# Swin block: the key mask as one two-tensor multiplication, lowering and exponent by quads

## The edit

The mask of a pair is one `tensor_tensor` of 128x768 in place of three `tensor_scalar` of 128x256; the layouts of `qk_t` and `k_blocks` are reordered so that the operands fit it. The lowering by the row maximum and the exponent are two operations of 128x384 each, one for each quad `e`, and TensorE waits for each quad's probabilities alone. `lowered_ok` and `probs_ok` therefore count two per pair.

```diff
         normed = sb("normed", [128, WIN, 2, PAD])
 
         tokens_t = sb("tokens_t", [128, QUADS, 2 * TOK])
-        qk_t = sb("qk_t", [128, 2, 2, 2, UNITS, TOK])
-        k_blocks = sb("k_blocks", [128, 2, 2, UNITS, HEADS, TOK])
+        qk_t = sb("qk_t", [128, 2, 2, 2, 2, 2 * TOK])
+        k_blocks = sb("k_blocks", [128, 2, 2, 2, 2, HEADS, TOK])
         v_blocks = sb("v_blocks", [128, 2, UNITS, HEADS, 2, MIX])
 
         row_top = sb("row_top", [128, 2, 4 * HEADS])
@@ -348,6 +348,10 @@
             return bank[:, :, :].rearrange("p b (m ut) -> p b m ut", m=2)
 
 
+        def quad_of(rows, p, e):
+            return rows[:, p % 2, :, :].rearrange("p (a e h) t -> p a e h t", a=2, e=2)[:, :, e, :, :]
+
+
         early_variance = [first_small[:, FIRST_STEPS - 1, :], small[:, 7, :]]
 
 
@@ -457,9 +461,11 @@
             def lower(p):
 
                 wait(pool, max_ok, p + 1)
-                wait(pool, probs_ok, p - 1)
-                pool.tensor_tensor(lowered[:, p % 2, :, :], biased[:, p % 2, :, :],
-                                   broadcast(row_top[:, p % 2, :], 2, TOK), ALU.subtract).then_inc(lowered_ok, 1)
+                wait(pool, probs_ok, 2 * (p - 1))
+                for e in range(2):
+                    pool.tensor_tensor(quad_of(lowered, p, e), quad_of(biased, p, e),
+                                       broadcast(row_top[:, p % 2, :].rearrange("p (a e h) -> p a e h", a=2, e=2)[:, :, e, :],
+                                                 3, TOK), ALU.subtract).then_inc(lowered_ok, 1)
 
             front_sums(1)
             front_centre(1)
@@ -532,23 +538,22 @@
 
                 wait(pe, biased_ok, p)
                 for e in range(2):
-                    u = 2 * pair + e
                     at = HEADS * TOK * e
                     for a in range(2):
                         for b in range(2):
                             rows = slice(PAD * a, PAD * a + PAD)
                             mm = pe.matmul(scores_ps[TOK * b:TOK * b + TOK, a, at:at + HEADS * TOK],
-                                           qk_t[rows, part, b, 0, u, :],
-                                           k_blocks[rows, part, b, u, :, :].rearrange("p h t -> p (h t)"),
+                                           qk_t[rows, part, 0, pair, b, TOK * e:TOK * e + TOK],
+                                           k_blocks[rows, part, pair, b, e, :, :].rearrange("p h t -> p (h t)"),
                                            start=True, stop=True)
                 mm.then_inc(scores_mm, 1)
 
 
             def turn_probs(p):
 
-                wait(pe, probs_ok, p + 1)
                 for e in range(2):
 
+                    wait(pe, probs_ok, 2 * p + e + 1)
                     wait(pe, probs_t_ok, 2 * (p - 1) + e + 1)
                     for h in range(HEADS):
                         mm = pe.transpose(probs_t_ps[:, e, 128 * h:128 * h + 128],
@@ -793,8 +798,8 @@
             def qk_out(part):
 
                 wait(act, qk_mm, part + 1)
-                act.activation(qk_t[:, part % 2, :, :, :, :].rearrange("p b m u t -> p b (m u t)"), pair_ps[:, :, :],
-                               ACT.Copy).then_inc(qk_ok, 1)
+                act.activation(qk_t[:, part % 2, :, :, :, :].rearrange("p m r b t -> p b (m r) t"),
+                               pair_ps[:, :, :].rearrange("p b (mr t) -> p b mr t", t=2 * TOK), ACT.Copy).then_inc(qk_ok, 1)
 
 
             def v_out(part):
@@ -812,10 +817,10 @@
 
             def exp(p):
 
-                wait(act, lowered_ok, p + 1)
-                act.activation(probs[:, p % 2, :, :, :, :].rearrange("p e h a t -> p a (e h) t"),
-                               lowered[:, p % 2, :, :].rearrange("p (a eh) t -> p a eh t", a=2), ACT.Exp
-                               ).then_inc(probs_ok, 1)
+                for e in range(2):
+                    wait(act, lowered_ok, 2 * p + e + 1)
+                    act.activation(probs[:, p % 2, e, :, :, :].rearrange("p h a t -> p a h t"),
+                                   quad_of(lowered, p, e), ACT.Exp).then_inc(probs_ok, 1)
 
 
             def tokens2_block_out(half):
@@ -861,10 +866,10 @@
             act.wait_ge(v_blocks_made, 1)
 
             act.wait_ge(first_qk_mm, 1)
-            act.activation(qk_t[:, 0, :, :, 0:2, :].rearrange("p b m u t -> p b m (u t)"),
+            act.activation(qk_t[:, 0, :, 0, :, :].rearrange("p m b t -> p b m t"),
                            qk_of(probs_t_ps)[:, :, :, 0:2 * TOK], ACT.Copy).then_inc(first_qk_ok, 1)
             act.wait_ge(qk_mm, 1)
-            act.activation(qk_t[:, 0, :, :, 2:UNITS, :].rearrange("p b m u t -> p b m (u t)"),
+            act.activation(qk_t[:, 0, :, 1, :, :].rearrange("p m b t -> p b m t"),
                            qk_of(pair_ps)[:, :, :, 2 * TOK:UNITS * TOK], ACT.Copy).then_inc(qk_ok, 1)
 
             act.wait_ge(small_step, 8)
@@ -1025,19 +1030,18 @@
 
             def mask_k(p, ready, count):
                 part, pair = divmod(p % PAIRS, 2)
-                units = slice(2 * pair, 2 * pair + 2)
 
                 wait(dve, ready, count)
-                for h in range(HEADS):
-                    ins = dve.tensor_scalar(k_blocks[:, part, :, units, h, :], qk_t[:, part, :, 1, units, :],
-                                            k_mask[:, h:h + 1], None, ALU.mult)
-                ins.then_inc(k_ok, 1)
+                dve.tensor_tensor(k_blocks[:, part, pair, :, :, :, :].rearrange("p b e h t -> p (b e) h t"),
+                                  broadcast(qk_t[:, part, 1, pair, :, :].rearrange("p b (e t) -> p (b e) t", e=2),
+                                            2, HEADS),
+                                  broadcast(broadcast(k_mask, 1, 4), 3, TOK), ALU.mult).then_inc(k_ok, 1)
 
 
             def top(p):
 
                 wait(dve, scores_mm, p + 1)
-                wait(dve, lowered_ok, p - 1)
+                wait(dve, lowered_ok, 2 * (p - 1))
                 dve.tensor_tensor(biased[:, p % 2, :, :].rearrange("p (ae h) t -> p ae (h t)", h=HEADS),
                                   scores_ps[:, :, 0:2 * HEADS * TOK].rearrange("p a (e n) -> p a e n", e=2),
                                   broadcast(broadcast(pos, 1, 2), 1, 2), ALU.add).then_inc(biased_ok, 1)

```

## What the kernel has to compute

```python
h = layernorm(x, norm1_g, norm1_b)                 # cut into windows of 64 tokens
q, k, v = heads_of(h @ qkv_w + qkv_b)              # 3 heads, 16 channels each
attn = einsum('bhnd,bhmd->bhnm', q * SCALE, k)
attn = softmax(attn + bias[None], axis=-1)         # bias by relative position
out = einsum('bhnm,bhmd->bhnd', attn, v) @ proj_w + proj_b
x = x + out
mlp = gelu(layernorm(x, norm2_g, norm2_b) @ fc1_w + fc1_b) @ fc2_w + fc2_b
return x + mlp
```

## The kernel as it stood

| what | value |
|---|---|
| median of 3 runs | 157.14 us |
| time of the profiled execution | 156.99 us |
| its span, slowest core | 155.2 us |
| VectorE (DVE) busy | 118.4 us, 76% |
| TensorE matmuls (PE) busy | 118.6 us, 76% |
| GpSimd (POOL) busy | 83.7 us, 54% |
| ScalarE (ACT) busy | 80.9 us, 52% |
| exponent, 128x768, ScalarE, 16 times | 845 ns each |
| chain that ended last, VectorE and TensorE | 49% and 33% of the span |
| chain, masked keys (`k_blocks`, L1032) | 21% of the span |

### One profiled run, no edit

One profiled execution on the slowest core, in us unless ns is written; L12 is line 12 of the kernel. 1 busy time (PEld: TensorE's weight loads), 2 busy tenths in 40 slices (PEclk: granted clock), 3 DMA queues, 4 the chain that ended last, 5 costly groups with the idle time before them and its releaser, 6 DMA issues.

```text
span 155.2 us, 4137 instructions; the slowest of 8 cores (147.6 to 155.2 us)
## 1 busy us (share of the span) xinstructions
PE 118.6 (76%) x1682; PEld 93.7 (60%) x1682; DVE 118.4 (76%) x301; ACT 80.9 (52%) x145; POOL 83.7 (54%) x128
## 2 busy tenths in 40 slices
PE   6565965972996974976694996589939979959992
PEld 3144644852685853765673685469737958848881
DVE  5884599999879999989998989996350399726541
ACT  3136274372088544467552386823297358838840
POOL 5347064357586259675369474379886222990000
PEclk9965598699699999999998799955685899999999
DMA  5899000000000000000000000000000001310113
GB/s 118 191 343 334 19 0 0 0 4 0 0 6 0 6 0 0 4 0 6 0 0 4 0 4 0 4 0 0 0 0 4 0 15 42 101 51 4 51 55 101
DMA packets 3346, 5.70 MB, mean 37 GB/s; under 512 B 256, under 2 KB 2688, under 8 KB 3200
## 3 DMA queue, kind: packets, MB, share of 16 engines
q1 hardware_dynamic: 3328, 5.45, 11.7%
HBM read 3.88 MB, written 1.57 MB: 35 GB/s over the span
## 4 chain that ended last, share of the span: by engine, by line
DVE 49%; PE 33%; issue 7%; ACT 4%; POOL 3%; DMA 2%; SPq 0%; DVEq 0%; POOLq 0%; ACTq 0%
DVE k_blocks L1032 21%; DVE biased L1041 8%; PE scores_ps L540 6%; DVE row_top L1046 6%; DVE stats L945 5%; PE probs_t_ps L617 4%; PE scores_ps L608 3%; PE probs_t_ps L554 3%; DVE tokens_both L1070 3%; PE pair_ps L516 2%; PE pair_ps L592 2%; DMA x_in<-x_front 2%; PE scores_ps L602 2%; PE mixed_ps L570 2%; PE single_ps L585 2%
## 5 line engine op out<-in xcount | busy, mean ns | idle before, releaser
L461 POOL TENSOR_TENSOR lowered<-biased,row_top 128x768 f32<-128x768 f32 x16 | 24.1, 1507 | 29.3 <-DVE row_top L1046 29.3
L1032 DVE TENSOR_SCALAR k_blocks<-qk_t,first_weights 128x256 f32<-128x256 f32 x48 | 36.8, 820 | 2.4 <-ACT qk_t L864 2.4
L540 PE MATMUL scores_ps<-k_blocks,qk_t 64*64 64x192 f32 x256 | 16.1, 373 | 22.1 <-DVE k_blocks L1032 22.1
L790 ACT ACTIVATE probs_t<-probs_t_ps 128x384 f32<-128x384 f32 x32 | 14.2, 489 | 27.0 <-PE probs_t_ps L554 26.6
L540 PEld LDWEIGHTS scores_ps<-k_blocks,qk_t 64*64 64x64 f32 x256 | 9.1, 145 | 24.8 <-DVE k_blocks L1032 24.1
L816 ACT ACTIVATE probs<-lowered 128x768 f32<-128x768 f32 x16 | 13.5, 845 | 13.3 <-POOL lowered L461 13.3
L395 POOL TENSOR_TENSOR rstd<-small,minus_half 128x8 f32<-128x8 f32 x12 | 20.0, 1675 | 0.0
L1070 DVE TENSOR_TENSOR tokens_both<-pair_ps,tokens_both 64x512 fp32r<-64x512 f32 x16 | 11.0, 689 | 10.2 <-ACT tokens_both L826 10.0
L1041 DVE TENSOR_TENSOR biased<-scores_ps,other_weights 128x768 f32<-128x768 f32 x16 | 15.3, 954 | 4.2 <-PE scores_ps L540 4.2
L1046 DVE TENSOR_REDUCE row_top<-biased 128x12 f32<-128x768 f32 x16 | 15.3, 954 | 0.6
L554 PE MATMUL probs_t_ps<-first_weights,probs 128*128 128x128 f32 x96 | 15.4, 302 | 0.0
(11 more groups left out here) (101 smaller groups left out, 216.4 us busy)
## 6 DMA issues: line engine op xcount, KB each, us to landing
x<-x_back SPq DMA_DIRECT2D x1, 1536.0 KB, 12.1
out<-x SPq DMA_DIRECT2D x8, 192.0 KB, 2.0
x_in<-x_front SPq DMA_DIRECT2D x3, 384.0 KB, 8.2
other_weights<-other SPq DMA_DIRECT2D x1, 472.0 KB, 7.4
x_in<-x_front SPq DMA_DIRECT2D x2, 192.0 KB, 2.9
first_weights<-first SPq DMA_DIRECT2D x1, 241.5 KB, 5.2
```

Of the source, the lines that this page charges most:

```text
L461: pool.tensor_tensor(lowered[:, p % 2, :, :], biased[:, p % 2, :, :], broadcast(row_top[:, p % 2, :], 2, TOK), ALU.subtract).then_inc(lowe ...
L540: mm = pe.matmul(scores_ps[TOK * b:TOK * b + TOK, a, at:at + HEADS * TOK], qk_t[rows, part, b, 0, u, :], k_blocks[rows, part, b, u, :, :]. ...
L790: act.activation(turned_probs_out(e), turned_probs(e), ACT.Copy).then_inc(probs_t_ok, 1)
L1032: ins = dve.tensor_scalar(k_blocks[:, part, :, units, h, :], qk_t[:, part, :, 1, units, :], k_mask[:, h:h + 1], None, ALU.mult)
```

## A guess before measuring

VectorE was taken to set the pace from about 17 to 102 us; 16 pairs at 0.87 us save 14 us, the split near zero and the end unchanged, giving 143 us, range 138 to 149.

## On the chip

Faster: a run takes 13.0% less time than it did.

The changed kernel takes 135.85 us (median of 4 runs, 135.54 to 136.18), against 157.46 us (4 runs, 155.09 to 157.93) for the kernel before. The ratio is 0.8702 with a 95% interval of 0.8599 to 0.8805: faster by 13%, about 20 us. The ratio is taken over undisturbed runs alone (median 156.1 us before): in some executions the cores of one half of the chip get a lower clock and take a few per cent longer, as cores 0 and 3 do in the profiled execution of the kernel before.

The account below looks back on a forecast made before the run.

Parts of the forecast that it names:

- the mask waits for GpSimd, and that one operation takes 0.96 us: VectorE's masks: part of the 2.3 us a pair is waiting for GpSimd; one operation takes about 0.96 us, saving 1.34 us.
- The step that failed: Pair loop: of 1.34 us saved a pair about 0.87 us arrives, 14 us over 16 pairs, with three engines nearly level.
- the end of the kernel stays as it is: From 105 us on: the change was to leave the time of this part as it was.
- the split into quads adds up to near zero: Split lowering and exponent: GpSimd pays about 0.17 us a pair, ScalarE somewhat more; TensorE gets the first quad 1 us earlier.
- The price of the lowering: GpSimd in the pair loop: one lowering of 1507 ns turns into two of about 839 ns.

## Afterwards

### Why the prediction was right in direction and too small

**What the time came from.** The main cause is that VectorE no longer stands still while GpSimd works. In the kernel before, the three key multiplications of a pair were issued right behind the row maximum, and the same maximum released GpSimd's lowering, which began 0.16 us after the first of them. From then on the second multiplication stood still until the lowering was through. Its own work is some 0.34 us; recorded was 1.56 us. The view of that line in the kernel before (shortest, median, longest, in ns), for all 48 multiplications and for the three of the pair at 64.6 us, beside which a lowering of 1.51 us ran:

```profile
L1032 DVE TENSOR_SCALAR k_blocks<-qk_t,first_weights x48: 340/405/1590, 13.4 to 100.1; 128x256 f32<-128x256 f32 x48
...
L1032 DVE TENSOR_SCALAR k_blocks<-qk_t,first_weights x3: 342/346/1562, 64.6 to 66.4; 128x256 f32<-128x256 f32 x3
```

The mask in one operation starts before the lowering and is done in 0.95 us. Its own work is no shorter: three of the old multiplications, left alone, last 0.87 us together, so what was saved is all waiting. With that mask alone, lowering and exponent left whole, the kernel took 135.4 us. The kernel before took 156.4 us on the same chip. With its three multiplications merely moved ahead of the row maximum it took 139.2 us, and with the new mask cut into three two-tensor operations 163.1 us. In the new layout, with the old three multiplications, it took 151.9 us. So neither the form of instruction nor the layout made the difference. What fits all six kernels is which engine's operation starts first, and whether there is a gap between VectorE's operations into which GpSimd's can get. The Trainium skill, page "SBUF — State Buffer", section "Who interferes with whom", says that VectorE and GpSimd share a pair of SBUF ports, that a VectorE instruction in a two-port mode, which `tensor_scalar` can enter, contends for it, and that whoever issues first has it for the whole instruction while the other "fully blocks"; a VectorE instruction with two inputs in SBUF contends with a GpSimd one that reads SBUF. By that rule the wait turns with the order of issue, and the traces agree: 1.56 us for a multiplication of 0.34 us before, and 2.12 us (the median) for a lowering of 1.47 us with the new mask alone. Whether the old multiplications ran in a two-port mode no trace shows.

**That the mask waits for GpSimd, and that one operation takes 0.96 us** was forecast rightly: the mean was 0.98 us, and the busy time of the masks fell by 21.1 us against 21.4 forecast (36.8 less 15.7).

**The step that failed** is the size of what reaches the end. The forecast let only 0.87 us of the 1.34 us saved in a pair arrive, 14 us in all, because three engines would be nearly level and wait for each other; no row gave the size of that discount. What arrived was 1.22 us a pair. The bias additions of the sixteen pairs mark the loop: from 17.1 to 102.2 us before, from 17.6 to 84.4 us after, so that 15 periods went from 85.1 to 66.8 us, 18.3 us less:

```profile
L1041 DVE TENSOR_TENSOR biased<-scores_ps,other_weights x16: 947/958/958, 17.1 to 102.2; 128x768 f32<-128x768 f32 x16
```

```profile
L1045 DVE TENSOR_TENSOR biased<-scores_ps,other_weights x16: 946/957/959, 17.6 to 84.4; 128x768 f32<-128x768 f32 x16
```

Of the busy time of the masks, 34.9 us lay between these two additions before and 14.2 us after, 20.6 us less, so about 89% of it arrived and not two thirds. The period of a pair went from 5.67 to 4.45 us. From 157.14 us, 18.3 us less is 138.8 us, still inside the range; what took the time below it is the end of the kernel, told next. TensorE's waits by the view of waits, from 20 to 80 us, show that the keys have stopped being the limit, first before, then after:

```profile
PE scores_ps L540 <- DVE k_blocks L1032: 15.0, 10, 3.2
```

```profile
PE scores_ps L545 <- DVE k_blocks L1035: 1.2, 1, 1.2
```

**That the end of the kernel stays as it is** held for its work, but not for the slowest core, and there it missed by 4.3 us, as much as the 14 us for the loop did. From the last bias addition to the end it was 53.0 us before (155.2 less 102.2) and 48.7 us after (133.1 less 84.4). The work there is the same, TensorE's granted clock is not. The busy time of the engines from 104 to 150 us in the kernel before, on its slowest core and then on core 4 of the same execution (clock in the third number from the end):

```profile
104.00:150.00 46.00, 40.35 (x516) 33.70 (x516) 24.72 (x66) 29.23 (x54) 24.40 (x35) 0.84 0.09 27
...
104.00:150.00 46.00, 34.93 (x534) 29.11 (x534) 24.21 (x65) 27.57 (x51) 22.27 (x33) 0.97 0.11 36
```

Core 4, at 0.97, needed 47.4 us for this end (147.6 less 100.2), no more than the changed kernel. Only cores 0 and 3, at 0.84 and 0.85, needed 53 us; the other six took 47.3 to 48.8 us, and the eight of the changed kernel 48.2 to 48.7. So the 22.1 us between the two spans are 18.3 from the loop and 4.3 from the end, where the slowest core's clock was higher, less 0.5 by which the loop began later. The 18.3 us are the change's own: the loop before lasted 84.7 to 85.2 us on all eight cores, whatever their clock. After the change no core ended more than 2.2 us behind another; before, the spread was 7.6 us. Why the clock was lower on some cores of the kernel before is not settled. It is seen in other runs too: in seven later ones of the kernel before, the mean clock of a core lay between 0.878 and 0.952, in the four of the changed kernel between 0.936 and 0.987. So part of the 20 us may come and go with the clock: against 153.72 us, the shortest time of the kernel before, the changed kernel is 17.9 us faster.

**That the split into quads adds up to near zero** was right beside the new mask: 135.4 us without it and 135.85 us with it, in runs that overlap. The reason given for it, about 1 us earlier for the first quad against dearer work, was not tested. With the old masks the split shortened the loop from 85.1 to 80.5 us, as a lowering of half the size holds one multiplication up for half as long and the third then no longer meets the next GpSimd operation.

**The price of the lowering** was forecast at about 839 ns a half and measured at 1019. I had weighed a mask that waits for GpSimd, and not GpSimd that waits for the mask. That did not undo the gain. GpSimd had room at first, 14.00 of 20 us busy from 17 to 37 us; further into the loop, from 37 to 57 us, it has little left, with 18.77 us of 20 busy. How much of the remaining period is owed to the held lowering is open.

### What to carry to other kernels

Compare the shortest with the longest duration of one and the same instruction, and look at what GpSimd does beside the long ones: a VectorE instruction that is held shows as busy, not as waiting, so a mean of 820 ns can hide 340 ns of work. Where both engines are released by one event, ask which starts first and put the wait on the engine that has room. Here one long VectorE operation that started first was safer than three short ones with gaps between them. A change of order can be nearly enough: moving the three multiplications ahead of the maximum shortened the loop by 13 us, the new mask alone by 16 us.

### What the runs showed of the hardware

- VectorE and GpSimd held each other up in both directions: a `tensor_scalar` of 256 elements went from 0.34 to 1.56 us beside a lowering, and a lowering of 768 elements from 1.47 to a median of 2.12 us beside a two-tensor mask.
- The same mask work as one two-tensor operation and as three of a third of its size differed by 28 us in the whole kernel (135.4 against 163.1 us), 21 of them in the loop (68.9 against 90.3 us) and most of the rest at the end on the slowest core.
- The `tensor_reduce` of 768 elements, which has one operand in SBUF, took 952 to 955 ns in all 32 instances before and after, whatever GpSimd did beside it.
- A `tensor_scalar` of 256 elements took 340 ns at the least, a `tensor_tensor` of 256 elements 409 ns.
